# Expert stage with one PSUM bank for each of its four products, and shared pieces and a down product among the experts

## The chip, the cores and the metric

The kernel runs on one core of one Trainium2 chip, as one program with a hand-written order of work for each engine. The metric is the time of one execution in device microseconds; less is better.

## What is computed

The input is x of 4 x 512 rows of 256 values (2048 rows). Three layers follow each other: half a mixture-of-experts block, attention, and the same block again, each behind a layer norm and added to x.

```python
x = x + 0.5 * ffn(layernorm(x))
x = x + attn(layernorm(x))
x = x + 0.5 * ffn(layernorm(x))
# ffn: 64 experts, the best 4 for each row, at most 32 rows an expert
xg = flat[tok_table]
g = einsum('ecd,efd->ecf', xg, gate_w)
u = einsum('ecd,efd->ecf', xg, up_w)
y = einsum('ecf,edf->ecd', silu(g) * u, down_w)
out = zeros.at[tok_table].add(y * w_table)
# two shared experts of 256 hidden values each, over all rows
out = out + einsum('nsf,sdf->nd', silu(sg) * su, sh_down_w)
# attn: 16 heads of 128, softmax over 512 keys, fp4 weights with scales
```

## The kernel before

Each pass over the mixture block is a lap (0 and 1). Rows are worked in chunks of 512, C, and the shared experts in pieces: `gate_up(n)` makes 128 hidden values of one chunk (12 matmuls of 512 columns in two banks), ScalarE makes `silu(n)`, VectorE `hidden(n)`, and ScalarE and GpSimd split the result into two planes (`hidden_high(n)`, `hidden_low(n)`). Four pieces make a chunk, and `down(c)` multiplies them by the down weights (48 matmuls of 256 columns into banks tb0 and tb1); `add_shared(c)` on VectorE adds them to x. There are 16 pieces and 4 downs a lap. Numbers go on over the laps: lap 1 has pieces 16 to 31 and downs 4 to 7.

The 64 experts are worked in 16 groups G of four, each expert on 32 of the 128 partitions. GpSimd fetches the rows with an indirect DMA (`gather(G)`, L2359). TensorE turns them (`turn_expert`, L445, bank b_x), ScalarE copies (`gathered`, L1093), TensorE multiplies by gate and up weights (`expert_in`, L457, bank b_act), ScalarE takes the silu (`expert_silu`, L1099), VectorE multiplies (`expert_hidden`, L1808), TensorE turns again (L464, bank b_h), ScalarE copies (L1105), TensorE multiplies by the down weights (`expert_out`, L474, banks b_y), ScalarE scales by the router's weight (`expert_out`, L1112), and GpSimd writes the rows into a buffer in memory with an indirect DMA (`scatter(G)`, L2368). When all 16 scatters have landed, SyncE reads the buffer back (`load_z`, L2795), and `combine(I)` adds four rows for each row of x, on VectorE (L1818 to L1823) or, for some tiles of lap 0, on GpSimd. After that the layer norm of a chunk can be taken (`statistics`, `power`, `shift`, `normalise`) and TensorE turns the chunk (`turn(4)`, L331): the attention begins.

PSUM has eight banks of 512 columns. Shared pieces use gate0/up0 (bank 0 of the pair) and gate1/up1; b_x lies in gate1 and b_h in up1, so the pieces that run near the experts (the numbers n % 16 in AMID) use bank 0 alone, and each waits for the one before it to leave that bank (`piece_ahead`). b_act is two buffers, in tb0 and tb1; b_y is two banks, 6 and 7, one for each half of the 256 output columns. Since b_act lies in tb, `down(1)` waits until all 16 groups are through (L397), and `expert_in` waits for `add_shared(0)`.

Each engine works its list strictly in order; semaphores make one wait for another. On GpSimd that list holds gathers, scatters, hidden_low and the preparation of the attention's first weights: `scale_weights(0, j)` (L2384), `range_weights` (L2394), `high_weights` (L2413), `low_weights` (L2418). range_weights(0, 0) needs the scale that VectorE works out in `scales_qk(0)` (minus_kappa, L1853) from `norm_qk(0)` on TensorE, which needs `squares_qk(0)` on ScalarE. SyncE's `load_vo(0)` (L2810) waits for low_weights(0, 1), since it overwrites raw_cs, the buffer of both; scale_weights(0, 2) and (0, 3) and then ScalarE's `squares(0)` (L1185) wait for that load.

The attention has 64 units of one head and one batch each; units 8 to 55 run in a loop, the first eight and last eight are written out. Lap 1 ends with `down(7)`, into which the sums of the last four tiles go as matmuls (`expert_sums`, L382), and its add_shared.

## Time and profile before

| | us |
|---|---|
| median of 3 runs | 1000.34 |
| lowest and highest | 999.28, 1001.88 |
| the profiled execution | 1000.68 |
| its span | 998.9 |
| TensorE busy | 929.5 (93%) |
| VectorE busy | 717.9 (72%) |
| ScalarE busy | 645.5 (65%) |
| GpSimd busy | 640.5 (64%) |

The span is from the first to the last instruction of the profiled execution. Busy shares are means over stages with different limits: the first 60 us are norms, router and the choice of rows, then comes the expert stage of lap 0 up to about 125 us, the attention from about 151 to 865, and lap 1 up to the end. PE is TensorE's matmuls, DVE VectorE, ACT ScalarE, POOL GpSimd, SP SyncE. The granted clock (PEclk) is a share of full speed.

### The profile page before, as it was taken

The page shows a single profiled execution, that of the slowest core. Times are in us where ns is not written, and L with a number is a line of the kernel's source. Part 1 is how long each engine was busy: PE and PEld are TensorE (multiplying, and loading weights), DVE is VectorE, ACT ScalarE, POOL GpSimd, SP SyncE. Part 2 cuts the span into 40 slices and gives each one's busy share as a digit, 9 for nine tenths or more (in the row PEclk, how much of TensorE's full clock was granted, in tenths as well). Part 3 has the DMA queues.
Part 4 walks back from the last instruction along what each step waited for, and adds up shares of the span by engine and source line. Part 5 has one row for each costly group of instructions (what it writes and reads, how often), then busy time and mean ns, then how long its engine had stood idle before and what let it go on. Part 6 is the DMA issues. An engine that isn't in the chain of part 4 may idle for free.

```text
span 998.9 us, 18955 instructions
## 1 busy us (share of the span) xinstructions
PE 929.5 (93%) x6028; PEld 591.8 (59%) x6028; DVE 717.9 (72%) x2006; ACT 645.5 (65%) x1410; POOL 640.5 (64%) x599
## 2 busy tenths in 40 slices
PE   4987878999999999999999999999999999987897
PEld 3764665566556556565565565566555556764476
DVE  7763278987787777778777777777776789873265
ACT  5625326988767777777777777777776878543421
POOL 2357567898666768868766866876676557146632
PEclk9999898999999999999999999999999999998799
DMA  8948454677655767986894885766585646447683
GB/s 334 410 164 316 152 190 173 133 137 128 137 101 126 158 143 186 177 184 134 189 195 85 149 151 93 145 108 136 101 146 85 117 95 109 129 163 263 252 315 122
DMA packets 302978, 165.60 MB, mean 166 GB/s; under 512 B 278176, under 2 KB 285600, under 8 KB 300832
## 3 DMA queue, kind: packets, MB, share of 16 engines
q1 hardware_dynamic: 297696, 146.56, 62.8%
q0 software_dynamic: 3072, 9.44, 2.8%
...
q8 instruction: 49, 0.80, 0.3%
...
## 4 chain that ended last, share of the span: by engine, by line
PE 77%; DVE 10%; DMA 4%; issue 3%; POOL 3%; ACT 2%; SPq 0%; DVEq 0%; ACTq 0%; POOLq 0%
PE b_o L109 5%; PE b_o L110 5%; PE b_o L111 5%; PE b_p L109 5%; PE b_s L109 5%; PE b_p L110 5%; PE b_p L111 5%; PE b_s L111 5%; PE b_s L110 5%; PE b_out L109 3%; PE b_out L110 3%; PE b_out L111 3%; PE b_v L109 3%; PE b_v L110 3%; PE b_v L111 3%
## 5 line engine op out<-in xcount | busy, mean ns | idle before, releaser
L2429 POOL TENSOR_TENSOR h<-pr,h 128x512 f16<-128x512 f32 x256 | 293.2, 1157 | 182.2 <-ACT h L1157 176.5
L1147 ACT ACTIVATE pr<-b_s,nmax,kappa 128x512 f32<-128x512 f32 x256 | 197.7, 775 | 29.7 <-DVE nmax L1886 29.3
L1883 DVE TENSOR_SCALAR_CACHE_REDUCE junk<-b_s 128x512 bf16<-128x512 f32 x256 | 175.4, 685 | 35.9 <-PE b_s L111 34.7
L1157 ACT ACTIVATE h<-pr 128x512 f16<-128x512 f32 x256 | 154.0, 626 | 3.3 <-DMA pT<-h 3.3
L1910 DVE SCALAR_TENSOR_TENSOR x<-b_out,rinv,x 128x256 f32<-128x256 f32 x256 | 110.5, 473 | 46.9 <-PE b_out L111 46.8
L109 PE MATMUL b_p<-xh,w 128*128 128x512 f16 x256 | 98.6, 385 | 1.5 <-DVE xh L1687 1.5
L109 PE MATMUL b_s<-kT,qT 128*128 128x512 f16 x256 | 97.6, 381 | 0.7 <-ACT pr L1147 0.7
L110 PE MATMUL b_p<-xh,w 128*128 128x512 f16 x256 | 98.0, 383 | 0.0
L111 PE MATMUL b_p<-xh,w 128*128 128x512 f16 x256 | 97.8, 382 | 0.0
L109 PE MATMUL b_o<-pT,v 128*128 128x512 f16 x256 | 97.1, 379 | 0.6 <-DMA pT<-h 0.5
L2334 POOL TENSOR_TENSOR hT<-hid,hT 128x512 fp32r<-128x512 f32 x32 | 42.9, 1348 | 84.6 <-ACT hT L1068 84.5
L111 PE MATMUL b_o<-pT,v 128*128 128x512 f16 x256 | 97.0, 379 | 0.0
L110 PE MATMUL b_o<-pT,v 128*128 128x512 f16 x256 | 97.0, 379 | 0.0
L111 PE MATMUL b_s<-kT,qT 128*128 128x512 f16 x256 | 97.0, 379 | 0.0
L110 PE MATMUL b_s<-kT,qT 128*128 128x512 f16 x256 | 97.0, 379 | 0.0
L109 PE MATMUL b_out<-wo,oT 128*128 128x256 f32 x256 | 94.7, 370 | 1.0 <-DVE x L1910 0.9
L1898 DVE SCALAR_TENSOR_TENSOR oT<-b_o,v_undo,oT 128x512 fp32r<-128x512 f32 x64 | 47.9, 749 | 52.6 <-ACT oT L1164 52.5
L1120 ACT ACTIVATE qT<-b_p,bqs 128x512 f16<-128x512 f32 x64 | 44.0, 687 | 54.5 <-PE b_p L111 53.6
L1128 ACT ACTIVATE kT<-b_p,bks 128x512 f16<-128x512 f32 x64 | 44.0, 687 | 53.8 <-PE b_p L111 52.8
L2435 POOL TENSOR_TENSOR v<-vs,v 128x512 f16<-128x512 f32 x64 | 74.2, 1161 | 3.6 <-ACT v L1136 3.6
L109 PE MATMUL b_v<-w,xh 128*128 128x256 f16 x256 | 69.9, 273 | 5.6 <-DVE minus_kappa L1853 4.4
L110 PE MATMUL b_out<-wo,oT 128*128 128x256 f32 x256 | 71.9, 281 | 0.0
...
## 6 DMA issues: line engine op xcount, KB each, us to landing
...
raw_cs<-in_heads SPq DMA_DIRECT2D x16, 1024.0 KB, 5.5
...
z<-zrows SPq DMA_DIRECT2D x16, 512.0 KB, 4.0
zrows<-zero SPq DMA_DIRECT2D x16, 512.0 KB, 3.1
zl<-zrows SPq DMA_DIRECT2D x16, 512.0 KB, 10.2
rows<-xn SPq DMA_DIRECT2D x8, 512.0 KB, 11.2
pT<-h SPq DMA_TRANSPOSE x256, 3.3
```

Source lines behind the costliest of these rows:

```text
L109: pe.matmul(out, lhs[0], rhs[0], start=first, stop=False)
L110: pe.matmul(out, lhs[0], rhs[1], start=False, stop=False)
L111: return pe.matmul(out, lhs[1], rhs[0], start=False, stop=last)
L1120: act.activation(qT[u % 2][0][:], b_p0[:], ACT.Identity, bias=bqs[:, pair_of(u) % 2, u % 2:u % 2 + 1]).then_inc(q["q_hi"], 1)
L1128: act.activation(kT[u % 2][0][:], b_p1[:], ACT.Identity, bias=bks[:, pair_of(u) % 2, u % 2:u % 2 + 1]).then_inc(q["k_hi"], 1)
L1147: act.activation(pr[n % 4][:], b_s[n % 3][:], ACT.Exp, bias=nmax[:, u % 2, i:i + 1], scale=kappa[:, s:s + 1], accum_out=rsum[:, u % 2, i:i ...
L1157: act.activation(h[n % 4][:, 0, :], pr[n % 4][:], ACT.Copy).then_inc(q["p_high"], 1)
L1883: dve.tensor_scalar(junk[n % 2][:], b_s[n % 3][:], 0.0, None, ALU.add, ALU.max, accum_out=peaks[:, n % 2:n % 2 + 1]).then_inc(q["peak_read ...
L1898: dve.scalar_tensor_tensor(out=oT[u % 2][1][:], in0=b_o[:], scalar=v_undo[:, p:p + 1].bitcast(F32), in1=f32(oT[u % 2][0][:]), op0=ALU.mult ...
L1910: ins = dve.scalar_tensor_tensor(out=xs, in0=b_out[:, t * D:(t + 1) * D], scalar=rinv[:, u % 4, i:i + 1], in1=xs, op0=ALU.mult, op1=ALU.add)
L2429: pool.tensor_tensor(h[n % 4][:, 1, :], pr[n % 4][:], h[n % 4][:, 0, :], ALU.subtract).then_inc(q["p_split"], 1)
L2435: pool.tensor_tensor(lo, vs[half][:].rearrange("p t f -> p (t f)"), hi, ALU.subtract).then_inc(q["v_lo"], 1)
```

## The change

b_x and b_h stay where they are. b_act becomes one buffer in rl0 (bank 6) and b_y one bank, rl1 (bank 7), of 256 columns. The router's banks rl are free in that stage; expert_in and expert_out now wait for idx_ready of the lap, and expert_in(G) for expert_hidden of the group before. tb is free of experts, so the two waits for them go. Pieces n % 16 from 8 to 14 all use bank 0. The down weights are laid out otherwise in memory: expert e takes row half e % 2 and 256 columns, so a group's down product is 4 matmuls of 256 columns and not 8 of 128. norm_qk(0) goes with group 9 (QK_AT) and not 12.

```diff
 ZPIECES = (4, 16)
-AMID = (8, 9, 10)
+AMID = (8, 9, 10, 11, 12, 13, 14)
...
-        b_x, b_h, b_act = gate1[:, 0:D], up1[:, 0:P], (tb0[:, 0:P], tb1[:, 0:P])
-        with ExitStack() as below:
-            for n in range(6):
-                below.enter_context(nc.psum_tensor(f"below{n}", [P, 512], F32))
-            b_y = below.enter_context(nc.psum_tensor("b_y", [P, 2, 512], F32))
+        b_x, b_h, b_act, b_y = gate1[:, 0:D], up1[:, 0:P], rl0[:, 0:P], rl1[:, 0:D]
...
-        CONSTS, PACE = 12, 5
+        CONSTS, PACE, QK_AT = 12, 5, 9
...
-        def down_of(G, k, e):
-
-            return raw[G % RAWS][k * F:(k + 1) * F, 4 * D + e * P:4 * D + (e + 1) * P]
+        def down_of(G, e):
...
                 else:
                     pe.wait_ge(q["x_added"], 2 * c)
-                if c % NCH == 1:
-                    pe.wait_ge(q["ehid_done"], NG * (lap + 1))
                 for t, mi in ([(t, mi) for mi in range(SM) for t in range(4)] if final else [(t, mi) for t in range(4) for mi in range(SM)]):
                     if final and t == 0:
...
                 s = G % 2
                 pe.wait_ge(raw_in[G % RAWS], 16 * (G // RAWS + 1))
                 pe.wait_ge(q["sb_x"], G + 1)
-                pe.wait_ge(q["x_added"], 2 * (NCH * (G // NG) + 1))
-                if G >= 2:
-                    pe.wait_ge(q["ehid_done"], G - 1)
+                if G % NG == 0:
+                    pe.wait_ge(q["idx_ready"], G // NG + 1)
+                if G > 0:
+                    pe.wait_ge(q["ehid_done"], G)
+                if G == QK_AT:
+                    pe.wait_ge(q["qk_ready"], 1)
                 for k in range(DC):
                     for e in range(EG):
-                        ins = pe.matmul(b_act[s][e * CAP:(e + 1) * CAP, :], xgT[s][:, k, e * CAP:(e + 1) * CAP],
+                        ins = pe.matmul(b_act[e * CAP:(e + 1) * CAP, :], xgT[s][:, k, e * CAP:(e + 1) * CAP],
                                         gate_up_of(G, k, e), start=(k == 0), stop=(k == DC - 1))
                 ins.then_inc(q["act_done"], 1)
 
@@ -466,14 +463,12 @@
             def expert_out(G):
                 s = G % 2
                 pe.wait_ge(q["sb_h"], G + 1)
+                if G % NG == 0:
+                    pe.wait_ge(q["idx_ready"], G // NG + 1)
                 pe.wait_ge(q["y_sb"], G)
-                if G == 12:
-                    pe.wait_ge(q["qk_ready"], 1)
-                for k in range(DC):
-                    for e in range(EG):
-                        ins = pe.matmul(b_y[e * CAP:(e + 1) * CAP, k, 0:P],
-                                        ehT[s][k * F:(k + 1) * F, e * CAP:(e + 1) * CAP], down_of(G, k, e),
-                                        start=True, stop=True)
+                for e in range(EG):
+                    ins = pe.matmul(b_y[e * CAP:(e + 1) * CAP, :], ehT[s][e % 2 * F:(e % 2 + 1) * F, e * CAP:(e + 1) * CAP],
+                                    down_of(G, e), start=True, stop=True)
                 ins.then_inc(q["y_done"], 1)
...
                 pe.wait_ge(q["qk_squared"], p + 1)
                 if p == 0:
-                    pe.wait_ge(q["y_sb"], 12)
+                    pe.wait_ge(q["ehid_done"], QK_AT)
...
                 pe.wait_ge(q["squared"], p + 1)
                 if p == 0:
-                    pe.wait_ge(q["y_sb"], NG)
+                    pe.wait_ge(q["ehid_done"], NG)
                 else:
                     pe.wait_ge(q["v_sum"], 2 * B * (p - 1) + 7)
-                pe.matmul((b_v[:, 0:2] if p else b_p1[:, D:D + 2]), ones[:], norms[:], start=True, stop=True).then_inc(q["normed"], 1)
+                pe.matmul((b_v[:, 0:2] if p else b_p0[:, D:D + 2]), ones[:], norms[:], start=True, stop=True).then_inc(q["normed"], 1)
...
```

The orders written out by hand are new on all engines. On TensorE in lap 0 (one call after another; `t` turn_expert, `i` expert_in, `h` expert_hidden, `o` expert_out):

```
before: gate_up(7) t0 t1 i0 i1 gate_up(8) t2 h0 t3 o0 i2 t4 h1 i3 t5 h2 o1 h3 i4 i5 o2 h4 o3 t6 i6 t7 t8 h5 i7 t9 h6 o4
        gate_up(9) h7 o5 i8 o6 i9 t10 o7 t11 i10 t12 h8 h9 o8 h10 i11 i12 o9 t13 h11 o10 t14 h12 i13 o11 t15 i14
        norm_qk(0) gate_up(10) h13 o12 i15 o13 h14 o14 h15 o15 down(1) gate_up(11) gate_up(12) norm(0) gate_up(13)
        down(2) gate_up(14) gate_up(15) turn(4) ... down(3) turn(5)
after:  gate_up(7) gate_up(8) t0 i0 t1 t2 i1 h0 t3 o0 i2 h1 gate_up(9) i3 t4 h2 o1 t5 i4 h3 o2 down(1) i5 t6 o3 t7 h4 i6
        t8 h5 o4 t9 i7 gate_up(10) h6 i8 o5 gate_up(11) norm_qk(0) t10 o6 i9 h7 t11 h8 o7 i10 gate_up(12) o8 i11 h9 t12
        h10 o9 i12 t13 h11 o10 i13 h12 t14 o11 t15 i14 h13 o12 h14 o13 i15 o14 h15 o15 norm(0) gate_up(13)
        down(2) gate_up(14) gate_up(15) down(3) turn(4)
```

In lap 1 gate_up(25), (26), (27) and down(5) stand among the experts (before: gate_up(25) alone), and gate_up(20) goes from between turn(11) and router(11) to behind rank(1).

GpSimd in lap 0 (`g` gather, `s` scatter, `hl` hidden_low, `scale` scale_weights and so on, of pair 0):

```
before: hl4 hl5 g0 ... g9 hl6 s0 g10 s1 scale0 scale1 g11 s2 s3 g12 s4 hl7 s5 g13 g14 s6 s7 g15 range0 high0 low0
        range1 high1 low1 s8 ... s15 hl8 scale2 scale3 hl9 high3 hl10 hl11 low3 range2 high2 low2 hl12 power(4)
after:  hl4 hl5 scale0 g0 g1 scale1 g2 ... g5 hl6 g6 ... g9 s0 hl7 s1 hl8 s2 g10 s3 g11 s4 hl9 g12 s5 range0 high0 g13 s6
        hl10 range1 high1 g14 g15 low0 s7 s8 low1 s9 s10 scale2 s11 hl11 s12 scale3 high3 s13 s14 s15 hl12
        range2 high2 hl13 hl14 hl15 low3 low2 power(4)
```

In lap 1 six hidden_low, (21) to (26), stand among gathers and scatters there, and two, (22) and (23), before. ScalarE's squares(0) goes from behind hidden_high(9) to ahead of expert_out(14). VectorE's order from the last group on: before `add_shared(1) hidden(10) hidden(11) scales(0) hidden(12) combine(0) combine(1) hidden(13) combine(2) combine(3) statistics(4)`, after `hidden(12) hidden(13) scales(0) add_shared(2) combine(0) hidden(14) combine(1) hidden(15) combine(2) combine(3) statistics(4)`; in lap 1 after: `add_shared(5) combine(16) ... combine(20) hidden(28) combine(21) hidden(29) hidden(30) combine(22) combine(23) add_shared(6) combine(24) combine(25) combine(26) hidden(31) combine(27) add_shared(7)`. Units 0 to 7 and 56 to 63 of the attention are reordered too.

## Rows read from the trace of the kernel before

**Rows 1.** Busy time by stretch: us, PE, PEld, DVE, ACT, POOL, PEclk, DMA share, GB/s

```profile
62.80:125.10 62.30, 49.05 (x669) 32.57 (x667) 18.59 (x65) 23.94 (x80) 41.32 (x43) 0.92 0.61 208
115.43:121.20 5.77, 5.77 (x49) 5.77 (x49) 0.69 (x1) 0.48 (x2) 4.55 (x5) 1.00 0.81 273
...
151.00:160.00 9.00, 7.42 (x26) 3.81 (x27) 7.13 (x10) 3.94 (x8) 8.07 (x8) 0.55 0.30 104
160.00:200.00 40.00, 37.87 (x230) 23.60 (x228) 36.36 (x98) 33.11 (x74) 33.28 (x33) 1.00 0.62 165
300.00:400.00 100.00, 99.27 (x571) 58.84 (x570) 76.57 (x211) 75.81 (x166) 72.46 (x65) 1.00 0.70 153
899.70:951.50 51.80, 40.72 (x602) 25.30 (x603) 14.79 (x55) 20.72 (x68) 33.58 (x34) 0.80 0.71 249
951.50:992.60 41.10, 38.84 (x228) 34.07 (x227) 28.61 (x46) 8.09 (x14) 11.75 (x8) 1.00 0.65 247
```

**Rows 2.** GpSimd's groups, 62.8 to 125.1: busy us, mean ns, idle before

```profile
L2368 POOL DMA_INDIRECT zrows<-y,slot_i x16 | 15.8, 985 | 5.7 <-issue 4.0 <-ACT y L1112 1.4 <-PE tb L111 0.3
...
L2334 POOL TENSOR_TENSOR hT<-hid,hT 128x512 fp32r<-128x512 f32 x3 | 3.8, 1279 | 0.1
L2384 POOL TENSOR_TENSOR raw_cs<-raw_cs 128x512 f32<-128x512 f32 x2 | 2.5, 1272 | 0.0
...
L2394 POOL TENSOR_SCALAR raw_cs<-raw_cs,qk_scale 128x512 f32<-128x512 f32 x2 | 1.4, 694 | 9.5 <-DVE minus_kappa L1853 9.5
```

**Rows 3.** GpSimd in order of time (start, us): first gather and last scatter

```profile
63.19 1.20 POOL L2359 DMA_INDIRECT xg<-rows,tok_i  x1 [1.64 <-DVE tok_i L1792]
...
124.06 0.97 POOL L2368 DMA_INDIRECT zrows<-y,slot_i  x1 [0.30 <-issue]
```

**Rows 4.** SyncE in order of time: load_vo(0) and the first z

```profile
114.91 0.33 SPq L2810 DMA_DIRECT2D raw_cs<-in_heads  x1
126.59 1.75 SPq L2795 DMA_DIRECT2D z<-zrows  x4
```

**Rows 5.** VectorE and TensorE in order of time: combine(0) and turn(4)

```profile
135.02 0.81 DVE L1818 TENSOR_TENSOR z<-z 128x512 f32<-128x512 f32 x1
...
151.07 1.97 PE L331 MATMUL b_p<-ident,axn 128*128 128x128 f32 x8 [4.84 <-ACT axn L1040]
```

**Rows 6.** VectorE in order of time, lap 1: combine(16), combine(17), hidden(27), add_shared(7)

```profile
957.29 0.69 DVE L1818 TENSOR_TENSOR zl<-zl 128x512 f32<-128x512 f32 x1 [9.16 <-DMA zl<-zrows]
...
961.60 0.68 DVE L1818 TENSOR_TENSOR zl<-zl 128x512 f32<-128x512 f32 x1
...
963.11 0.68 DVE L1733 TENSOR_TENSOR hid<-up,sil 128x512 f32<-128x512 f32 x1
...
992.64 1.34 DVE L1742 SCALAR_TENSOR_TENSOR x<-tb,x 128x512 f32<-128x512 f32 x2 [4.73 <-PE tb L111]
```

**Rows 7.** The experts' products in order of time: expert_in(0), (1), silu, expert_hidden, expert_out(0)

```profile
68.03 1.23 PE L457 MATMUL tb<-raw,xgT 128*32 128x128 f32 x32
...
68.74 0.22 ACT L1099 ACTIVATE esil<-tb 128x64 f32<-128x64 f32 x1 [0.22 <-PE tb L457]
...
69.00 0.29 DVE L1808 TENSOR_TENSOR ehid<-tb,esil 128x128 f32<-128x128 f32 x1 [1.31 <-ACT esil L1099]
...
73.65 0.45 PE L474 MATMUL b_y<-raw,ehT 64*32 64x128 f32 x16 [0.19 <-ACT ehT L1105]
```

**Rows 8.** TensorE in order of time, lap 1: turn(11) and router(11), gate_up(20) between them

```profile
872.57 1.04 PE L331 MATMUL b_p<-ident,xn 128*128 128x128 f32 x8
...
876.25 1.09 PE L344 MATMUL rl<-xT,rw 128*128 128x512 f32 x4
```

**Rows 9.** The page's DMA issues: KB each, median us from issue to landing

```profile
raw_cs<-in_heads SPq DMA_DIRECT2D x16, 1024.0 KB, 5.5
...
z<-zrows SPq DMA_DIRECT2D x16, 512.0 KB, 4.0
```

**Rows 10.** GpSimd's scatters in lap 1, 899.7 to 951.5, grouped

```profile
L2368 POOL DMA_INDIRECT zrows<-y,slot_i x16 | 15.6, 973 | 9.7 <-ACT y L1112 7.1 <-issue 2.6
```

1246 lines of the change are left out of this document (623 added, 623 removed).

## The prediction

> **What bounds the kernel now.** I read the busy times by stretch first. In the long middle (300 to 400 us) TensorE is busy 99.27 of 100 us at full granted clock, and the change leaves the loop over units 8 to 55 as it is; nothing is to be had there. The room is in the two expert stages and what follows each: 62.8 to 125.1 has TensorE idle for 13 us at granted clock 0.92, 151 to 160 runs at 0.55, mostly the lower of the two levels (1.2 of 2.4 GHz), after an idle wait, and 899.7 to 951.5 has 11 us idle at 0.80 [rows 1].
>
> Then I asked what ends the first expert stage, with GpSimd's instructions grouped and in order. It issues 16 gathers and 16 scatters there, each 0.97 us and 0.30 of issue, and it stands still for 9.5 us before the first L2394, waiting for VectorE's minus_kappa [rows 2]. Eight scatters are queued behind that wait; they go out one after another once it is over, the last from 124.06 to 125.03 [rows 3]. The sum of products (load_z) cannot start before the last one has landed: SyncE issues it at 126.59 [rows 4]. VectorE begins combine(0) at 135.02, and TensorE turns the first chunk of the attention at 151.07, 16.05 later, after 4.84 us idle [rows 5]. So the chain is GpSimd queue, z load, VectorE, turn(4). The second stage has the same shape and no attention behind it: the last scatter, VectorE's first combine at 957.29 after 9.16 us of waiting, then 35.35 us to the last add_shared at 992.64 [rows 6].
>
> **The change part by part.** The banks. expert_in gets one bank instead of two, so it waits until the group before is through expert_silu and VectorE's expert_hidden. Two expert_in run back to back in 1.23 us now, 0.6 each; with silu (0.22), expert_hidden (0.29) [rows 7] and the handovers a serial chain is about 1.3 us a group. Before, 16 groups take 62 us less the start, over 3 us each [rows 1]. So the chain hides behind the rest, and I put it at 0 (behind TensorE on its queue would be the next turn and out, and a further wait is bounded by 16 times 0.7, 11 us a stage, if nothing lay beside it). The Trainium skill (Perfetto Trace Analysis, Optimizing Tensor Performance) says that independent matmul groups should rotate through banks so that one's evacuation overlaps the next. By that rule the 0.7 of each group would stand open, 22 us in two laps and a time near 1018; the trace, with groups over 3 us apart, speaks against that, and no run here shows the single bank yet.
>
> The down product: 8 products of 128 columns in 16 records, 0.45 us, become 4 of 256 columns. The 8 lie on different row halves and column quarters and clearly overlap, so 4 longer ones last between 0.35 (half the records) and 0.9 (nothing gained): -0.1 to +0.45 a group; I take +0.1, near the two-pass expert_in of 0.6, beside GpSimd's queue, so 0 on the path.
>
> TensorE's room. down(1) and pieces 11 and 12 go from behind the experts to between them; a down costs 5.77 us [rows 1], a piece 2.85 (873.40 to 876.25, [rows 8]): 11.5 us a lap into 13 and 11 us of idle time. In lap 0 down(3) also moves ahead of turn(4), out of the start of the attention.
>
> GpSimd, first stage. Its work from the first gather (63.19) to the last scatter's end (125.03) is 61.84 less waits of 9.5 and some 1.8 beside, 50.6 us [rows 2, 3]. Ahead of the last scatter come hidden_low(8) to (11), 4 x 1.28, scale_weights(0, 2) and (0, 3), 2 x 1.27, and a cast that I put at the 0.7 of L2394 [rows 2]; scale_weights(0, 0) goes before the first gather, where it lies in a wait: 50.6 + 5.1 + 2.5 + 0.7 - 1.3 = 57.6 us. The 9.5 us wait shrinks because norm_qk moves from group 12 to 9. But a new one comes: load_vo(0) starts when low_weights(0, 1) is done (issued at 114.91 [rows 4]) and takes 5.5 us [rows 9]; scale_weights(0, 2) is now only two scatters behind (2.55), so about 3.0 us of waiting, with scatters 11 to 15 queued behind it. From low_weights(0, 1) to the last scatter's end is then 0.3 + 5.5 + 1.3 (scale) + 5 x 1.27 + 1.3 (hidden_low(11)) + 1.3 (scale) + 0.7 = 16.7 us, where it was 10.1. The work of that part is 7 x 1.27 + 1.3 + 2.5 + 0.7 = 13.4 us, which leaves 44.2 up to low_weights(0, 1): it ends at 107.4 plus waits. Those waits: none shown for the new order; bounded by 1.3 (all covered) and the 11.3 of before. Scatter 3 has down(1) ahead of it on TensorE, up to 3.8; the qk scale some 2 to 3. I take 6.5, in the middle: low_weights(0, 1) at 113.9, last scatter at 130.6, 5.6 later than before. z is issued 1.6 after it and takes 4.0 [rows 4, 9]: 136.2, where combine(0) starts at 135.02 today: +1.2. One more hidden stands ahead of statistics(4), 0.7. turn(4) comes 1.9 us later, at 153.
>
> ScalarE, same place: squares(0) now stands ahead of expert_out(14), expert_hidden(15) and expert_out(15), and waits for scale_weights(0, 2). TensorE's expert_out(15), pieces 13 to 15 and down(2) wait behind that until about 122.7; down(2) and its add end near 134 to 136, just level with z. So it costs 0, but the cover is thin; without it 1 to 2 us.
>
> The start of the attention. After turn(4) TensorE is busy 45.3 of 49 us up to 200 [rows 1], down(3) among it. It now runs in the wait for turn(4). VectorE is at 36.36 of 40 from 160 to 200 [rows 1] and loses only the add of down(3), so not all of the 5.8 comes through: bounds 2 and 8 (8 if the 0.55 clock after the idle goes too); I take -5.0. Lap 0 in sum: +1.9 - 5.0 = -3.1.
>
> Before the second stage. gate_up(20) leaves its place between turn(11) and router(11), a path that goes on to mask, ranks and tokens [rows 8]; high and low (1.6 us) show instead: -1.25.
>
> Second stage. GpSimd gets four more hidden_low ahead of the last scatter, 4 x 1.27 = 5.1; its waits for y were 7.1 [rows 10], and a fuller queue swallows some: between 0 and 5.4 of these, I take -2.7. That is +2.4; with the 1.25 of the way there the last scatter comes 1.15 later.
>
> The tail. TensorE's work after the last expert falls by 11.5 of 38.84 us [rows 1], but the bound changes. Pieces 28, 29 and 30 all use bank 0, and hidden(28) stands behind five combines on VectorE: 5 x 1.51 [rows 6] = 7.6, hidden 0.65, then piece 29 (2.85), silu and hidden 1.4, piece 30 and the same 4.2, piece 31 and half a down (5.7), 32 expert_sums 6.9, the last half 2.9: about 32 us without, 35 with a low clock on piece 29. I take 33.2 in place of 35.35: -2.15 (bounds -4 and 0).
>
> Sum: -3.1 - 1.25 + 2.4 - 2.15 = -4.1; against the profiled execution's own 1000.68 us (span 998.9 and 1.8 around it) that is 996.6. The other reordering, of units 0 to 7 and 56 to 63, has no row of its own; I take 0 for it, between -2 and +4. The median of before, 1000.34, is 0.03% off that execution, so the sum holds against either; about 0.3% (3 us) is what a measurement of this kernel can tell from no change.
>
> **The rivals.** *GpSimd's waits go away* (22%). For it: the 9.5 us wait has a known cause that is moved, and it is the largest. Against it: down(1) and the V load put new waits into the same queue. With 1.3 us up to low_weights(0, 1) the last scatter ends at 125.4 and turn(4) comes 5.2 us earlier than forecast; the second stage swallows all of 5.4, another 2.7: 996.6 - 5.2 - 2.7 = 988.7.
>
> *GpSimd's waits stay as long as they were* (25%), the side of slower. Place: the GpSimd queue from the first gather to the last scatter, whose order puts shared pieces and the weights of V ahead of scatters. Price: waits of 11.3 instead of 6.5 in the first, nothing absorbed in the second (+2.7), and the serial bank 0 in the tail at its bound (+2.2): 996.6 + 4.8 + 2.7 + 2.2 = 1006.3. It decides from where low_weights(0, 1) ends after about 118 us and the last scatter of lap 1 after 954. For it: 7.1 us of waits for y in the second stage without any special cause [rows 10]; against it: a fuller queue waits less.
>
> *The halves no longer overlap* (8%), so that the change doesn't do what it says: y products of different row halves in one bank run one after another, 0.9 us, +0.45 x 32 = 14 us of TensorE time, half of it covered: 1001. The trace shows the halves only in two banks. Beside it: the Trainium skill (TensorEngine Tiling, Gotcha 1: PSUM Pressure) says that row tiles cannot access one bank at a time; here each pair of tiles writes other column quarters, and no row of before shows that case.
>
> **How the numbers follow.** Forecast 45%, 996.6, its own range 991.5 to 1002. The range of all, 988 to 1006, leaves out some 2 in 10 at the ends. Faster by over 0.3% (under 997.3): 0.45 x 0.58 + 0.22 + 0.02 = 0.5; within: 0.45 x 0.38 + 0.06 (of the second) + 0.05 (of the third) = 0.28; slower: 0.22.
>
> **What would show each step.** The last scatter of lap 0 near 130.5 and a wait of some 3 us of GpSimd for raw_cs before L2384; turn(4) at 153 with down(3) ahead of it; a wait of ScalarE before squares(0) for GpSimd; the last scatter of lap 1 at 951 to 954; TensorE waiting for hid before pieces 29 and 30 in the tail. I am wrong if the last scatter of lap 0 ends before 126 or after 134, if down products take over 0.7 us, or if expert_in shows waits for ehid of over 5 us a lap that GpSimd's queue doesn't cover.

## The result, and the profile after

The kernel with the change takes 1016.42 us (median of 9 runs, 1012.83 to 1018.44) beside 1000.62 for the kernel before (10 runs): ratio 1.0149, 95% interval 1.0131 to 1.0167. It is slower by 1.5%; the forecast was 996.6, range 988 to 1006. The profiled execution took 1016.92, its span is 1015.0, 16.1 longer than before.

I first set the same events of both traces side by side and summed the differences, stage by stage, against the terms of the forecast. Starts are from the instructions in order of time.

| stage | before | after | difference | forecast |
|---|---|---|---|---|
| start to turn(4) | 151.07 | 157.76 | +6.7 | +1.9 |
| turn(4) to unit 11's last softmax | 140.74 | 140.42 | -0.3 | -5.0 |
| to the first gather of lap 1 | 608.28 | 608.53 | +0.3 | -1.25 |
| to the last scatter's end | 51.29 | 56.98 | +5.7 | +2.4 |
| to combine(16) | 5.91 | 4.86 | -1.1 | 0 |
| to the last add_shared(7) | 35.35 | 40.14 | +4.8 | -2.15 |
| sum | | | +16.1 | -4.1 |

Five of the six terms are off to the slow side by 1.5 to 7 us, combine(16) by 1.1 to the fast side. The first row is worse than it looks. The first gather is at 61.01 and was at 63.19, and this is chance: over all the traces below it lies between 60.05 and 63.18 with either orders ahead of it. Counted from the first gather, turn(4) is 96.8 us on in place of 87.9, +8.9. The stage itself varies too: up to the last scatter's end it takes 61.8, 63.2 and 64.6 us in three traces that share the orders of before up to there (before, e10_down3, e12_router), and 70.9 to 72.7 in five with those of after (after, e2_first, e4_tail, e9_units, e16_lap1).

The busy times by stretch, of the stretches that answer to [rows 1], show how long TensorE stands still in the two expert stages and in the tail.

```profile
61.00:131.90 70.90, 57.28 (x581) 37.78 (x580) 22.24 (x72) 28.91 (x89) 48.70 (x48) 0.95 0.55 185
906.70:963.70 57.00, 48.92 (x537) 30.80 (x535) 18.45 (x58) 24.41 (x75) 38.85 (x38) 0.97 0.69 240
963.70:1010.00 46.30, 35.77 (x176) 30.94 (x176) 25.69 (x44) 4.57 (x8) 6.97 (x5) 0.85 0.57 219
```

The first expert stage is 9 us longer and TensorE idles 13.6 of it, as much as before (13.2); in the second it idles 8.1 in place of 11.1, and the stage is 5 longer. The work moved in has filled no idle time of a stage that kept its length. The start of the attention is best cut at its own events, turn(4) to the first softmax and from there to unit 8's first; two rows of before, then two of after:

```profile
151.07:166.53 15.46, 13.95 (x65) 7.58 (x65) 13.16 (x21) 6.07 (x10) 11.78 (x11) 0.74 0.29 100
166.53:253.74 87.21, 85.08 (x503) 52.32 (x502) 73.10 (x207) 72.48 (x158) 77.07 (x76) 1.00 0.73 150
...
157.76:170.11 12.35, 10.64 (x45) 5.12 (x46) 10.31 (x18) 4.38 (x7) 8.63 (x9) 0.72 0.71 260
170.11:260.12 90.01, 84.17 (x475) 48.84 (x474) 74.61 (x206) 73.07 (x158) 76.53 (x74) 0.98 0.67 128
```

The first stretch is 3.1 us shorter and the second 2.8 longer. down(3) is gone from the second, and still TensorE is busy nearly as long and idles 5.8 us in place of 2.1, while VectorE is busy 74.6 of 90.0 us: neither is full, and TensorE waits more. In the tail TensorE is busy 35.8 of 46.3 us at 0.85.

The GpSimd and SyncE queues in the first stage, and the two waits that stand behind them (in order of time; start, us):

```profile
90.65 1.28 POOL L2328 TENSOR_TENSOR hT<-hid,hT 128x512 fp32r<-128x512 f32 x1 [8.88 <-ACT hT L1063]
...
121.31 1.26 POOL L2378 TENSOR_TENSOR raw_cs<-raw_cs 128x512 f32<-128x512 f32 x1 [2.99 <-DMA raw_cs<-in_heads]
...
130.93 0.97 POOL L2362 DMA_INDIRECT zrows<-y,slot_i  x1 [0.30 <-issue]
...
115.92 0.33 SPq L2804 DMA_DIRECT2D raw_cs<-in_heads  x1
...
133.47 5.29 SPq L2789 DMA_DIRECT2D z<-zrows  x5
...
122.60 0.63 ACT L1179 ACTIVATE square<-raw_cs 128x512 bf16<-128x512 f32 x1 [5.02 <-POOL raw_cs L2378]
...
124.30 1.08 PE L470 MATMUL rl<-raw,ehT 64*32 64x256 f32 x8 [6.01 <-ACT ehT L1100]
```

They answer to [rows 2 to 4]. The 9.5 us wait for minus_kappa is gone, and one of 8.88 has taken its place: hidden_low(8) waits for hidden_high(8), which waits until down(1), now among the experts, has read the planes. With the 2.43 of gather(9) ahead of it that is 11.3 us of waits up to the end of low_weights(0, 1) at 115.89, as many as were counted for the kernel before. The wait of 2.99 for the V load stands where the forecast put it (3.0), and the last scatter ends at 131.90 (forecast 130.6). Behind it ScalarE waits 5.02 before squares(0), and TensorE 6.01 before expert_out(15).

VectorE between the landing of z and the norm, and TensorE's down(3) and turn(4) (answering to [rows 5]):

```profile
136.80 0.69 DVE L1812 TENSOR_TENSOR z<-z 128x512 f32<-128x512 f32 x1 [0.18 <-DMA z<-zrows]
...
141.33 0.69 DVE L1727 TENSOR_TENSOR hid<-up,sil 128x512 f32<-128x512 f32 x1 [2.92 <-POOL hT L2328]
...
143.40 1.37 DVE L1817 TENSOR_TENSOR x<-x,z 128x256 f32<-128x256 f32 x1
...
146.47 1.37 DVE L1814 TENSOR_TENSOR z<-z 128x256 f32<-128x256 f32 x1
...
151.87 1.41 DVE L1659 BATCH_NORM_STATS2 stats<-x 128x6 f32<-128x256 f32 x4
...
147.61 0.58 PE L109 MATMUL tb<-dw,hT 128*128 128x256 f32 x1 [6.12 <-POOL hT L2328]
...
157.76 1.09 PE L327 MATMUL b_p<-ident,axn 128*128 128x128 f32 x8 [1.95 <-ACT axn L1035]
```

combine(0) starts at 136.80 (forecast 136.2), so up to here the sum seems to hold; it does so by luck, since all of it was counted from a first gather at 63.19 and this one was 2.2 us sooner. Then hidden(14), ahead of combine(1), waits 2.92 for hidden_low(12), and 256-column operations take 1.37 us in place of 0.42. statistics(4) starts at 151.87, 15.1 after combine(0); before it was 144.12, 9.1 after.

The tail, TensorE and VectorE (answering to [rows 6]):

```profile
965.04 0.58 PE L109 MATMUL tb<-dw,hT 128*128 128x256 f32 x1 [3.38 <-POOL hT L2328]
...
977.51 0.50 PE L109 MATMUL gate<-xT,gw 128*128 128x512 f32 x1 [2.18 <-DVE hid L1727]
...
983.48 0.50 PE L109 MATMUL gate<-xT,gw 128*128 128x512 f32 x1 [1.41 <-DVE hid L1727]
...
994.26 0.58 PE L109 MATMUL tb<-dw,hT 128*128 128x256 f32 x1 [4.91 <-DVE x L1736]
...
968.55 0.69 DVE L1812 TENSOR_TENSOR zl<-zl 128x512 f32<-128x512 f32 x1 [7.36 <-DMA zl<-zrows]
...
992.92 1.28 DVE L1736 SCALAR_TENSOR_TENSOR x<-tb,x 128x512 f32<-128x512 f32 x2
...
1008.69 1.34 DVE L1736 SCALAR_TENSOR_TENSOR x<-tb,x 128x512 f32<-128x512 f32 x2 [6.87 <-PE tb L111]
```

Pieces 29 and 30 wait for hid (2.18 and 1.41), as forecast. What wasn't forecast is the wait of 4.91 before down(7): it needs add_shared(6), and VectorE does that at 992.92, though down(6) was through at 972.4. It stands behind hidden(29) and (30), which wait 3.76 and 3.79 for silu, and behind combine(22) and (23).

The products themselves (answering to [rows 7]): an expert_out, and expert_in with its one wait for ehid in the first stage.

```profile
69.61 0.64 PE L470 MATMUL rl<-raw,ehT 64*32 64x256 f32 x8
...
72.11 0.64 PE L454 MATMUL rl<-raw,xgT 128*32 128x128 f32 x16 [1.87 <-DVE ehid L1802]
```

### The profile page after: what moved, and what is told of

Its sections match the earlier page's. It is cut to its first block, busy times and chain, and to the rows that moved or that the text cites. A ratio compares the mean times of both kernels' runs of the same rounds, so it can differ in the third digit from the quotient of the medians.

```text
span 1015.0 us, 18416 instructions
## 1 busy us (share of the span) xinstructions
PE 934.7 (92%) x5772; PEld 591.6 (58%) x5772; DVE 719.3 (71%) x2006; ACT 646.9 (64%) x1410; POOL 640.4 (63%) x599
## 4 chain that ended last, share of the span: by engine, by line
PE 77%; DVE 10%; POOL 4%; issue 4%; DMA 3%; ACT 2%; SPq 0%; ACTq 0%; DVEq 0%; POOLq 0%
PE b_o L109 5%; PE b_o L111 5%; PE b_o L110 5%; PE b_p L109 5%; PE b_s L109 5%; PE b_p L111 5%; PE b_p L110 5%; PE b_s L111 5%; PE b_s L110 5%; PE b_out L109 3%; PE b_v L109 3%; PE b_out L110 3%; PE b_out L111 3%; PE b_v L110 3%; PE b_v L111 3%
```

## The experiments

All ratios are to the kernel before on the same chip, with 95% intervals. "The mended tail" means e4_tail, on which later ones build.

**Banks and products against orders.** First the two halves of the change apart: new banks and products with the orders of before (a minus marks the kernel after).

```diff
-AMID = (8, 9, 10, 11, 12, 13, 14)
+AMID = (8, 9, 10)
-        CONSTS, PACE, QK_AT = 12, 5, 9
+        CONSTS, PACE, QK_AT = 12, 5, 14
 # the five orders: those of before, but norm_qk(0) ahead of expert_in(14),
 # expert_in(25) behind expert_hidden(22)
```

> The banks and products of the change alone: b_act one buffer in rl0, b_y one bank rl1, down product of 4 x 256 columns, with the orders of before on all five engines and pieces 8, 9, 10 alone on bank 0 (two calls had to move: norm_qk(0) ahead of expert_in(14), expert_in(25) behind expert_hidden(22)). Theory A (the loss sits in the new orders): the profile of after shows a product at 0.64 us in place of 0.45 and a single wait of 1.87 us for ehid, both beside longer groups; so 1000.6, within 3 us. Rival B (one bank for each product costs time in itself): 32 groups x 0.2 us more is 6.4, and up to 0.5 us more a group for the missing second buffer gives 1007 to 1017, the time of after.

Measured: 1011.51, ratio 1.0119 (1.0090 to 1.0147). Theory A falls for this combination: with the old orders the banks and products cost 11 us. The next two take them apart, in the kernel before.

```diff
-                for k in range(DC):
-                    for e in range(EG):
-                        ins = pe.matmul(b_y[e * CAP:(e + 1) * CAP, k, 0:P],
+                for e in range(EG):
+                    ins = pe.matmul(b_y[e * CAP:(e + 1) * CAP, 0, 0:D],
...
```

> The kernel before with the down product alone changed: 4 products of 256 columns into one bank (b_y's first), down weights laid out for it, b_act still two buffers, all orders of before. Theory P (the longer product costs the 11 us that the banks and products cost together): a product takes 0.64 in place of 0.45, 32 x 0.19 = 6 us of TensorE, all of it on the path: 1006. Theory Q (the single b_act is what costs): the 0.19 lies beside the longer steps of a group, 1000.2 to 1002.

```diff
-        b_x, b_h, b_act = gate1[:, 0:D], up1[:, 0:P], (tb0[:, 0:P], tb1[:, 0:P])
+        b_x, b_h, b_act = gate1[:, 0:D], up1[:, 0:P], (tb0[:, 0:P], tb0[:, 0:P])
-                if G >= 2:
-                    pe.wait_ge(q["ehid_done"], G - 1)
+                if G >= 1:
+                    pe.wait_ge(q["ehid_done"], G)
```

> The kernel before with b_act alone changed: one buffer (tb0's) in place of two, so expert_in(G) waits for expert_hidden(G-1); expert_in(25) had to go behind expert_hidden(22); product and all other orders as before. Theory Q: in the profile with both changes and these orders TensorE waits 5.2 us for ehid in the first expert stage and 4.1 in the second, at pairs of expert_in that stand back to back, and the last scatter comes 3.9 and 2.3 to 5.9 us later after the first gather; these go to the end: 1005 to 1009. Theory P: the waits are covered by GpSimd's queue, 1000.2 to 1002.

Measured: the product alone 1001.99, ratio 1.0008 (0.9986 to 1.0030); the single b_act alone 1012.33, ratio 1.0119 (1.0103 to 1.0136). Theory Q holds: the product costs nothing (a product takes 0.64 us in e5_down too), the missing second buffer all of it. The waits of TensorE in the first and second expert stage of e8_one_act (us in total, times, longest):

```profile
PE tb L457 <- DVE ehid L1808: 4.9, 5, 1.6
PE up L464 <- DVE ehid L1808: 0.8, 1, 0.8
...
PE tb L457 <- DVE ehid L1808: 4.3, 6, 1.3
PE up L464 <- DVE ehid L1808: 1.2, 2, 0.8
```

The kernel before has none of the first kind and 1.7 us of the second in either stage. The last scatter is 68.1 us behind the first gather in the first stage, where it was 61.8, and 55.8 where it was 51.3. But the waits don't come through as idle time. The two stages of e8_one_act by stretch, against those of before in [rows 1]:

```profile
61.80:130.00 68.20, 54.18 (x667) 34.95 (x665) 17.95 (x64) 24.06 (x80) 41.36 (x43) 0.80 0.56 190
904.60:960.00 55.40, 44.26 (x591) 26.07 (x592) 14.85 (x54) 20.93 (x68) 33.18 (x34) 0.72 0.66 230
```

TensorE idles 14.0 and 11.1 us, where it was 13.2 and 11.1; what grows is its busy time for the same work, by 5.1 and 3.5 us, at a granted clock of 0.80 in place of 0.92 and 0.72 in place of 0.80. So the price of the single buffer is measured, but how much of it is waiting and how much the clock behind many short waits is not separated, and a part of what these two traces differ by can be chance: e12_router, with the orders of before, has 0.82 and 64.6 us in the first stage. That the price hangs on pairs of expert_in is the next test.

```diff
-            expert_in(1)
             gate_up(8)
+            expert_in(1)
 # so also (5), (12), (29) behind the next expert_out, (17) behind expert_hidden(16),
 # (23) behind turn_expert(25); b_act single as above
```

> The kernel before with one b_act (1012.3) and six expert_in moved away from the one before them: (1) behind gate_up(8), (5), (12) and (29) behind the next expert_out, (17) behind expert_hidden(16), (23) behind turn_expert(25). Theory Q (the single buffer costs where two expert_in stand back to back): of TensorE's 10.8 us of waits for ehid about half go, and 3 to 6 us off the time: 1006 to 1009. Rival: the waits only come up behind the next instruction: 1011 to 1013.

Measured: 1005.00, ratio 1.0034 (1.0014 to 1.0053), even a little better than Q forecast: moving six calls takes the ratio from 1.0119 to 1.0034, some 8 of the 12 us, and expert_in's waits from 9.2 us to 5.0, since fewer uses of the buffer follow each other at once. In the kernel after, where expert_in stands apart throughout, its waits for ehid are 1.9 us in the first stage (above) and 0.2 in the second.

**First half against second half.** The new banks and products with the new orders up to unit 55 only, and from unit 56 on only.

```diff
 # e2_first: orders of after up to unit 55, of before from unit 56 on
+AMIDS = ((8, 9, 10, 11, 12, 13, 14), (8, 9, 10))
 # e3_second: the other way round
+AMIDS = ((8, 9, 10), (8, 9, 10, 11, 12, 13, 14))
-            return 0 if n % 16 in AMID else n % 2
+            return 0 if n % 16 in AMIDS[n >= 16] else n % 2
```

> The kernel after up to unit 55, and from unit 56 on the orders and the use of bank 0 of before. Theory A: in the profiles the loop over units runs 6.4 us later in after than in before, and from there on nothing is lost if the orders are the cause: 1000.6 + 6.4 = 1007.0, within 2. Rival B: what is lost in the second stage belongs to the banks, not to its order: 1007 plus some 5 to 8 = 1012 to 1015.

> The orders of before up to unit 55 (with the new banks and products), and the kernel after from unit 56 on. Theory A: 1016.4 - 6.4 = 1010.0, within 2, so that both halves add up to the loss of after. Rival B: if the first stage's loss belongs to the banks, it stays, 1016. A third outcome, under 1008, would say that the two halves are not independent.

Measured: 1014.61, ratio 1.0140 (1.0117 to 1.0163), and 1013.23, ratio 1.0126 (1.0104 to 1.0149). Neither is what A said, since the old half pays for the single b_act (above). Each half of the new orders loses about as much as the old half loses with a single b_act, so these two don't tell more; what they tell is that the gain is nowhere.

**The tail.**

```diff
             combine(19)
+            hidden(28)
+            add_shared(6)
             combine(20)
-            hidden(28)
             combine(21)
             hidden(29)
-            hidden(30)
             combine(22)
+            hidden(30)
             combine(23)
-            add_shared(6)
```

> The kernel after, with VectorE's last 19 calls in another order: hidden(28) and add_shared(6) ahead of combine(20), hidden(29) ahead of combine(22), hidden(30) ahead of combine(23), hidden(31) ahead of combine(25). Theory A: in the profile of after down(6) is done at 972.4, add_shared(6) runs at 992.9 to 994.1 behind combine(22) and (23), and down(7) waits 4.9 us for it; with the add at about 978 down(7) starts when piece 31 is through, 989.2 or 3 us sooner since pieces 29 and 30 wait less: 5 to 8 us less, 1008.5 to 1011.5. Rival C (the one bank of pieces 28 to 30 sets the end): the waits of 2.2 and 1.4 us stay, down(7) waits for its own planes instead, 1014 to 1016.4.

Measured: 1008.12, ratio 1.0069 (1.0049 to 1.0090), 8 us off by VectorE's list alone. add_shared(6) moves from 992.92 to

```profile
976.04 1.28 DVE L1736 SCALAR_TENSOR_TENSOR x<-tb,x 128x512 f32<-128x512 f32 x2
```

and combine(16) to the last add takes 32.45 us (968.02 to 1000.47), near the forecast's 33.2, where the kernel after had 40.14. Pieces 29 and 30 still wait, 1.41 and 1.77: rival C's waits are there and don't set the end.

**What sets turn(4).** Three sets of moves, each on the mended tail; e13 holds that of e7 too.

```diff
 # e6_head, VectorE; power(4) and normalise(4) likewise; down(3) behind turn(4) and its add behind keys_of(3)
             combine(0)
-            hidden(14)
             combine(1)
-            hidden(15)
             combine(2)
             combine(3)
             statistics(4)
+            hidden(14)
-            combine(4)
             shift(4)
+            hidden(15)
+            combine(4)
```

> The kernel with VectorE's tail reordered (1008.1) and the end of the first stage reordered too: VectorE does combine(0) to (3) and statistics(4) ahead of hidden(14) and (15), GpSimd power(4) ahead of hidden_low(14) and (15), ScalarE hidden_high(12) ahead of silu(14) and normalise(4) ahead of hidden_high(15), and down(3) goes back behind turn(4) as in before, with add_shared(3) behind keys_of(3). Theory A (turn(4) is late because combine(1) to (3) stand behind hidden(14), which waits 2.9 us, and (15)): statistics(4) at 143 in place of 151, turn(4) at 150 to 152 in place of 157.3, and the loop starts 4 to 6 us sooner: 1002 to 1004. Rival D (the 5.8 us of down(3) put back into the start of the attention cost what is gained): turn(4) sooner, but unit 8 at the same time, 1007 to 1008.5.

```diff
 # e7_squares, ScalarE
-            squares(0)
             expert_out(14)
             expert_hidden(15)
             expert_out(15)
+            squares(0)
```

> The kernel with VectorE's tail reordered (1008.1), and squares(0) back behind expert_out(15) on ScalarE, nothing else. Theory A: TensorE's wait of 6.0 us before expert_out(15) goes, down(2), pieces 14 and 15 come 5 us sooner, so hidden(14) no longer waits 2.9 us between combine(0) and (1): turn(4) at about 154.4, 2 to 3 us off the whole: 1005 to 1006. Rival: combine(0) waits for z anyway, and slower two-input operations beside GpSimd take the 2.9: 1007.5 to 1008.5.

```diff
 # e13_queue, GpSimd, and squares(0) as in e7
-            hidden_low(8)
             scatter(2)
             gather(10)
+            hidden_low(8)
...
-            scale_weights(0, 2)
...
             scatter(13)
+            scale_weights(0, 2)
             scatter(14)
             scatter(15)
+            scale_weights(0, 3)
+            high_weights(0, 3)
```

> The kernel with VectorE's tail reordered (1008.1) and GpSimd's list in the first stage changed: hidden_low(8) behind gather(10) and not ahead of scatter(2), where it waits 8.9 us; scale_weights(0,2), which waits 3.0 us for the V load, behind scatter(13); scale_weights(0,3) and high_weights(0,3) behind scatter(15); squares(0) behind expert_out(15) on ScalarE. Theory I (the queue ahead of the last scatter sets turn(4)): last scatter 131.4 less 2.6, 3.0 and 3.3 = 122.5, turn(4) 3 to 5 us sooner: 1003 to 1005. Rival J (behind the scatter it is norm(0), pieces 13 to 15 and down(2) that set combine(0) and turn(4)): the scatter comes as forecast, turn(4) stays at 156 to 158: 1007 to 1009.

Measured: 1014.15, ratio 1.0136 (1.0108 to 1.0163); 1009.01, ratio 1.0079 (1.0062 to 1.0097); 1009.52, ratio 1.0081 (1.0046 to 1.0116). None helps. In e6 turn(4) comes 3 us sooner, at 154.33, and the first softmax no sooner (169.77, 169.59 in e4_tail); from the loading of ScalarE's table ahead of it (168.47) to unit 3's last (219.08) it then takes 50.6 us in place of 45.4, which is the price of down(3) put back at that place in these orders, rival D. (The expectations call that load "the first softmax", and unit 11's last softmax "that of unit 12"; the spans compared are the same in every trace.) In e7 and e13 the 6 us wait only moves on, to the norm of the V weights ahead of piece 13:

```profile
126.00 0.96 POOL L2362 DMA_INDIRECT zrows<-y,slot_i  x1 [0.30 <-issue]
...
125.73 0.59 PE L514 MATMUL b_p<-norms,ones 128*128 128x2 f32 x2 [5.37 <-ACT square L1181]
...
137.28 0.69 DVE L1736 SCALAR_TENSOR_TENSOR x<-tb,x 128x512 f32<-128x512 f32 x1 [2.19 <-PE tb L111]
...
137.89 0.68 DVE L1812 TENSOR_TENSOR z<-z 128x512 f32<-128x512 f32 x1
```

The last scatter of e13 ends at 126.96, 4.4 us sooner than in e4_tail, and combine(0) no sooner: it stands behind add_shared(2), which waits for down(2), which stands behind norm(0) on TensorE. So two chains end level at combine(0), and a mend of one shows nothing in the time. The next two mend the second alone, and both.

```diff
 # e14_norm: TensorE; squares(0) behind silu(13) and hidden_high(12) ahead of silu(14) on ScalarE
-            norm(0)
             gate_up(13)
             down(2)
+            norm(0)
 # VectorE
-            scales(0)
             add_shared(2)
+            scales(0)
...
+            combine(2)
             hidden(15)
-            combine(2)
 # GpSimd: low_weights(0, 3) and (0, 2) between hidden_low(13), (14) and (15)
 # e15_norm_queue: the same, and GpSimd's list of e13_queue
```

> The kernel with VectorE's tail reordered (1008.1), and the norm of the V weights taken out of the way: norm(0) behind down(2) on TensorE, squares(0) behind silu(13) and hidden_high(12) ahead of silu(14) on ScalarE, add_shared(2) ahead of scales(0) and combine(2) ahead of hidden(15) on VectorE, low_weights(0,3) and (0,2) between the hidden_low of pieces 13 to 15 on GpSimd. The queue up to the last scatter is untouched (131.4). Theory K (norm(0) ahead of piece 13 is half of it): down(2) starts near 122 and not 130, add_shared(2) is long done when z lands at 136.1, hidden(14) does not wait between the combines; combine(0) stays at 136, turn(4) comes at 150 to 152 in place of 157.3: 1001.5 to 1004. Rival L (slow two-input operations beside GpSimd, and VectorE's work, set it): turn(4) at 155 or later, 1006 to 1008.

> As e14_norm, and the queue of the first stage as in e13_queue (hidden_low(8) behind gather(10), scale_weights(0,2) behind scatter(13), (0,3) and its cast behind scatter(15)). Theory K: with both out of the way the last scatter at 126 to 127 counts: z at 131.5, turn(4) at 146 to 149: 998 to 1001, level with the kernel before or under it. Rival M (norm(0) alone is what counts, z is not late): as e14_norm. Rival L: 1005 to 1008.

Measured: 1008.20, ratio 1.0063 (1.0041 to 1.0085), alone; 1002.87, ratio 0.9998 (0.9978 to 1.0019), together. The mended tail had 1.0069. One chain gives nothing that can be measured, both give 7 us. In e14's trace turn(4) is at 155.95 and four two-input operations beside GpSimd's cost 3.9 us between combine(0) and statistics(4), so rival L's time came and its sign too; but e15 has as much of them, 4.5 us, and gains. In e15:

```profile
129.30 0.69 DVE L1736 SCALAR_TENSOR_TENSOR x<-tb,x 128x512 f32<-128x512 f32 x1 [2.18 <-PE tb L111]
...
132.36 0.69 DVE L1812 TENSOR_TENSOR z<-z 128x512 f32<-128x512 f32 x1 [0.85 <-DMA z<-zrows]
...
143.95 0.58 PE L109 MATMUL tb<-dw,hT 128*128 128x256 f32 x1 [8.89 <-POOL hT L2328]
...
151.26 1.03 PE L327 MATMUL b_p<-ident,axn 128*128 128x128 f32 x8
```

add_shared(2) is done before z lands, combine(0) is at 132.36. turn(4) is still only at 151.26, behind down(3), which waited 8.89 for the plane of hidden(15) and then took 7.3 us (5.77 at full clock [rows 1]). That is 88.4 us behind the first gather, level with before (87.9).

**The start of the attention.** The orders of before for units 0 to 7, and in the kernel before the move of down(3) alone.

```diff
 # e9_units: from queries(0) to unit 7 the orders of before, down(3) and add_shared(3) stay ahead
 # e10_down3, in the kernel before
+            down(3)
             turn(4)
...
-            down(3)
             turn(5)
 # VectorE: hidden(14), add_shared(2), hidden(15) ahead of statistics(4); ScalarE and GpSimd:
 # the planes that down(3) needs likewise ahead of normalise(4) and, up to hidden_low(14), of power(4)
```

> The kernel with VectorE's tail reordered (1008.1), and the orders of units 0 to 7 of before on all engines from queries(0) on; down(3) stays ahead of turn(4) and its add ahead of queries(0). From the first softmax to that of unit 12 the kernel before takes 126.6 us with down(3) in it, the kernel after 129.4 without. Theory E (the new order of these units costs what moving down(3) gains): 126.6 or less, at best 120.8, so 3 to 8 us off: 1000.5 to 1005.5. Rival F (VectorE bounds these units, TensorE's room is worth nothing): 126.6 and no less, 1005.3. Rival G (late weights or z, not the order): no change, 1008.

> The kernel before with down(3) alone moved ahead of turn(4), for which hidden(14), add_shared(2) and hidden(15) go ahead of statistics(4) on VectorE, hidden_high(14), silu(15), hidden_high(15) ahead of normalise(4) on ScalarE and hidden_low(13), (14) ahead of power(4) on GpSimd. The step forecast as -5.0. Theory H (the step holds): statistics(4) 2.6 us later, 5.8 us of TensorE out of the first units, 996 to 998. Rival F (VectorE bounds the first units): turn(4) 2.6 us later or more and nothing gained: 1002 to 1004.

Measured: 1012.42, ratio 1.0101 (1.0068 to 1.0134); 1007.59, ratio 1.0075 (1.0040 to 1.0109). The interval of e9 overlaps that of the mended tail, and from the table load to unit 11's last softmax it takes 129.0 us (129.4 there, 126.6 in before): the order of the units gives back next to nothing, which leaves rival G, though what is late was not pinned down. e10 is the forecast's step by itself, and it costs 0.75%:

```profile
152.21 0.58 PE L109 MATMUL tb<-dw,hT 128*128 128x256 f32 x1 [6.09 <-POOL hT L2334]
...
159.45 1.04 PE L331 MATMUL b_p<-ident,axn 128*128 128x128 f32 x8
...
177.76 1.94 PE L331 MATMUL b_p<-ident,axn 128*128 128x128 f32 x8 [4.16 <-DVE kT L1835]
...
298.07 0.78 ACT L1147 ACTIVATE pr<-b_s,nmax,kappa 128x512 f32<-128x512 f32 x1
```

down(3) waits 6.09 for its plane at its new place, and turn(4) is at 159.45 in place of 151.07. From there to unit 11's last softmax it takes 138.62 us, where the kernel before, with down(3) in it, takes 140.74. So 5.8 us of TensorE's work taken out of that stretch seem worth 2.1, and even these lie elsewhere. Up to the first softmax it takes 12.4 us in place of 15.5, since turn(4) now follows down(3) and not an idle wait (granted clock 1.00 in place of 0.74). From the first softmax on, where down(3) stood, it takes 0.9 longer. The third row above says why: in before, down(3) runs from 167.92 and turn(5) follows it at 173.86 without a wait, in 1.04 us. Without down(3), turn(5) waits 4.16 us for VectorE's kT and then runs at the low clock, 1.94 us (0.63 granted from 179 to 184). down(3) had stood in a gap that VectorE's chain keeps open.

**Before and in the second stage.**

```diff
 # e12_router, in the kernel before; silu(21) and hidden(21) later too
             turn(11)
-            gate_up(20)
             router(11)
             logits(11)
-            gate_up(21)
+            gate_up(20)
             turn_mask(1)
             rank(1)
+            gate_up(21)
             down(4)
```

> The kernel before with gate_up(20) moved from between turn(11) and router(11) to behind logits(11), gate_up(21) behind rank(1), and silu(21), hidden(21) behind the weights' exponential and sum_weights(1). The step forecast as -1.25. Theory: turn(11) to router(11) takes 2.7 in place of 3.7 us, the first gather 1 to 1.5 us sooner: 999 to 1000.5. Rival (the piece only moves into the next step of the same path, between logits(11) and the mask): the gather comes at the same time, 1000.5 to 1002.

```diff
 # e16_lap1, GpSimd, on the mended tail
-            hidden_low(23)
             gather(23)
             scatter(16)
             gather(24)
+            hidden_low(23)
...
-            hidden_low(24)
             scatter(19)
+            hidden_low(24)
```

> The kernel with VectorE's tail reordered (1008.1) and, in the second stage, hidden_low(23) behind gather(24), where it stood ahead of gather(23) and waited 3.9 us, and hidden_low(24) behind scatter(19), where it stood ahead of it and waited 2.9. Theory I2 (waits of the queue): last scatter 3 to 6 us sooner, 51 to 54 us behind the first gather in place of 57, and the end with it: 1002.5 to 1005. Rival N (the second stage is set by TensorE's and ScalarE's steps for the experts, GpSimd waits elsewhere instead): 1007 to 1009.

Measured: 1006.84, ratio 1.0045 (1.0028 to 1.0062); 1016.86, ratio 1.0151 (1.0129 to 1.0173). Both are worse than their kernels. In e12 turn(11) to router(11) is 2.9 us, and the first gather of lap 1 comes at

```profile
905.42 1.11 POOL L2359 DMA_INDIRECT xg<-rows,tok_i  x1 [1.40 <-DVE tok_i L1792]
```

31.6 us behind turn(11) and not 27.5: piece 21 now stands right ahead of down(4), pieces 22 and 23 and candidates(1) on TensorE. Which of the moves costs it was not tested, and the profiled execution was the slowest of the ten (1010.86), at a granted clock of 0.89 in the last 35 us ahead of that gather (1.00 in before). In e16 the queue no longer waits for hidden_high, and TensorE and GpSimd wait for VectorE instead, since hidden(25), which needs the plane of piece 23, stands ahead of the experts' hidden values on VectorE:

```profile
929.73 0.48 PE L461 MATMUL up<-ident,ehid 128*128 128x128 f32 x1 [4.65 <-DVE ehid L1802]
...
937.38 0.99 POOL L2362 DMA_INDIRECT zrows<-y,slot_i  x1 [4.23 <-DVE ws L1795]
```

**The mends together.** e15_norm_queue with four more moves.

```diff
 # VectorE, first stage
             combine(1)
-            combine(2)
             hidden(15)
+            combine(2)
 # VectorE, tokens of lap 1: hidden(21) behind indices(1)
 # TensorE, tail
             expert_out(31)
+            gate_up(28)
             down(6)
-            gate_up(28)
 # ScalarE, tail: hidden_high(28) ahead of silu(29), hidden_high(29) ahead of silu(30)
 # VectorE, tail: add_shared(5) hidden(28) combine(16) combine(17) add_shared(6) combine(18)
 #   hidden(29) combine(19) combine(20) hidden(30) combine(21) combine(22) hidden(31) combine(23) ...
```

> The kernel e15_norm_queue (level with before) with four more moves: hidden(15) ahead of combine(2), since down(3) waits 8.9 us for its plane there; hidden(21) behind indices(1), out of the way to the tokens; gate_up(28) ahead of down(6), where TensorE idles 4.3 us for hidden_low(27), and hidden(28) ahead of combine(16); in the tail add_shared(6) behind combine(17), hidden(29) behind (18), hidden(30) behind (20), hidden(31) behind (22). Theory (orders, not work, are what is left): down(3) 2 us sooner and turn(4) 1 us; 0.6 us to the first gather; in the tail piece 28 fills the idle wait and its own wait of 2 us goes, 5 us sooner: together 4 to 7 us under e15_norm_queue, ratio 0.993 to 0.997. Rival (TensorE's low clock after an idle wait and slower two-input operations take it back): ratio 0.998 to 1.002.

Measured: 992.28 (6 runs, 990.06 to 994.61), ratio 0.9918 (0.9901 to 0.9935). It beats both kernels, by more than was expected. The same events again: turn(4) at 147.93, unit 11's last softmax at 285.16 (6.7 sooner than before, of which 2.9 are the first gather's, at 60.30), the last scatter 55.6 us behind the first gather, and from combine(16) to the last add 26.4 us where before has 35.35:

```profile
951.93 0.39 PE L109 MATMUL tb<-dw,hT 128*128 128x256 f32 x1 [0.94 <-POOL hT L2328]
...
955.63 0.69 DVE L1812 TENSOR_TENSOR zl<-zl 128x512 f32<-128x512 f32 x1 [3.29 <-DMA zl<-zrows]
...
958.68 1.28 DVE L1736 SCALAR_TENSOR_TENSOR x<-tb,x 128x512 f32<-128x512 f32 x2
...
982.03 1.34 DVE L1736 SCALAR_TENSOR_TENSOR x<-tb,x 128x512 f32<-128x512 f32 x2 [2.04 <-PE tb L111]
```

down(6) starts with a wait of 0.94 at full clock (after: a wait of 3.38, and 0.58 in place of 0.39 for the first record), and the add of down(6) is done at 959.96. The second expert stage by stretch:

```profile
895.00:950.00 55.00, 50.24 (x549) 32.34 (x550) 18.88 (x59) 25.38 (x77) 38.15 (x38) 1.00 0.71 246
```

TensorE has the full clock all through this stage and the tail, where before has 0.80 in the stage, e15_norm_queue 0.96 and then 0.88 in the tail. That fits the gain beyond what was expected; no run takes the clock's part from that of the orders.

## Why the prediction was wrong, step by step

*The banks and the product.* "I put it at 0" for the single b_act was right for the new orders and by luck: what makes it so is not that groups are over 3 us apart on the average (rows of before, with the same mean, give 12 us in e8_one_act) but that no two expert_in stand back to back (e11_unpaired takes back some 8 of the 12). The mean of a stage was the wrong number to set against a chain; its pairs were the right one. The rule that I set beside it (the Trainium skill, Perfetto Trace Analysis, Optimizing Tensor Performance) speaks true for the old orders, though with 12 us and not 22. The product was mis-sized (0.64 for 0.45, +0.19 and not +0.1) and costs nothing, as forecast (e5_down). The 8 records of the 4 products take 0.64 in one bank, between the 0.35 of a full overlap and the 0.9 of none, so the rival that the halves no longer overlap is out. The Trainium skill's rule on row tiles (TensorEngine Tiling, Gotcha 1: PSUM Pressure) would have them one after another, and the trace doesn't show that; whether the 0.19 more comes of the shared bank is not shown.

*GpSimd in the first stage, "I take 6.5, in the middle".* This step failed, and luck hid it. The scatter at 131.9 (forecast 130.6) and combine(0) at 136.8 (136.2) look right to 1.3 us, but the sum starts from a first gather at 63.19 and this one was at 61.01. From the first gather on, the last scatter ends 70.9 us on and not 67.4. The work was right (43.6 us up to low_weights(0, 1), forecast 44.2), and so was the V wait of 2.99; the waits ahead of it were 11.3 us (8.88 of hidden_low(8), which I hadn't named, behind down(1), and 2.43 of gather(9)) and not 6.5. That is the condition of the rival "GpSimd's waits stay as long": low_weights(0, 1) ends 54.9 us behind the first gather, which with before's start is its "about 118".

*ScalarE, "so it costs 0, but the cover is thin".* This step failed. The coupling was seen, and its end (the add of down(2) at 135.93, forecast 134 to 136) was right; what was missed is what stands behind it. hidden(14) waits for piece 14's turn through silu(14), hidden_high(12) and hidden_low(12), and stands ahead of combine(1). "One more hidden, 0.7" was in truth 2.9 of waiting, 0.6 for the hidden and some 2.3 of slower operations. So turn(4) came 4.8 later than forecast. That two level chains set it is shown: 1.0069 with neither mended, 1.0081 and 1.0063 with one, 0.9998 with both.

*The start of the attention, -5.0.* This failed too, by 4.7, and it was the largest term. Its bounds were 2 to 8, and 2.1 is what e10_down3 shows, the low end, and that falls ahead of the first softmax, where the clock is what changed; in the new orders 0.3 came through. I took TensorE's busy share as the measure of what bounds this stretch, and didn't ask what turn(5) would wait for with down(3) gone: 4.16 us for VectorE's kT. And the work was not free at its new place: down(3) needs the last hidden_low, waits 6 to 9 us for it and then runs at the lower clock, so that turn(4) comes behind it in e10, e15 and e17.

*Piece 20, -1.25.* turn(11) to router(11) fell from 3.68 to 2.67 us, as forecast, and turn(11) to the first gather rose from 27.52 to 28.93. That hidden(20) and (21) stand between the key searches there is read from VectorE's list; no run tested it alone. e12_router shows that a step out of one place of a serial path lands in another.

*GpSimd in the second stage, +2.4.* It is +5.7: four hidden_low (5.1) came through whole, nothing was swallowed; GpSimd idles 18.2 us in this stage after and before. That was the rival "GpSimd's waits stay as long" (25%), right in both stages, and it gave 1006.3 only since it shared the wrong terms. e16_lap1 shows that these waits can't be moved away singly. How well this stretch is known: the same orders took 53.6 us in e1_products and 57.2 in e2_first.

*The tail, -2.15.* +4.8 instead. The serial bank 0 was costed right (32.45 measured once add_shared(6) is out of the way, 33.2 forecast). I had worked out TensorE's chain and not asked where on VectorE the add stands that down(7) waits for. This was the cheapest to find, since down(7)'s wait on add_shared(6) is in the code.

None of the three signs of being wrong that the prediction names showed (last scatter of lap 0 at 131.9, products at 0.64 us, 1.9 and 0.2 us of waits for ehid). They watched one end time and two prices, and the loss lay in what stands behind a wait on each queue.
